# Layers 1 and 2 of a three-layer graph network: the maximum taken over the gathered rows alone, a node's own term added behind it, and the backward scans left out there

## The edit

The two scans of layers 1 and 2 work on different data, and the stages are cut in another way. `first_maxima` replaces `scan_forward(0)`. It makes all flags from two small matmuls for the whole edge list (is the next edge of the same source?), spreads them over the partitions by TensorE, and ScalarE writes them twice: as `same`, and as `reset`, which is 0 inside a run and -2^127 at its start. The scan is now `max(previous + reset, value)`. Only the last column of a run keeps the maximum; the others are set to zero. GpSimd issues the 100 look-ups in one sequence, straight into the table.
`layers` replaces `project` and `scan_forward` for both layers, in one stage without a barrier inside. It normalises in place, multiplies chunk by chunk with all chunks in rising order, stores the rows (VectorE copies them out of PSUM), then gathers and scans the gathered rows alone; TensorE adds up the own term, with a matmul of `hide` that puts -2^127 into all columns but the last of a run; VectorE adds the two, and ScalarE applies the relu and takes both sums. The order of the gathers is written out without a loop. The formulas of the coefficients are moved into a function and unchanged.

```diff
+BIG = 2.0 ** 127
-        run(scan_forward, 0)
-        for l in range(1, L):
-            run(project, l)
-            run(scan_forward, l)
+            run(first_maxima)
+            run(layers)
 # first_maxima, GpSimd: look-ups
-                g.tensor_copy(node[:, q, :], m.meta[:, bass.ds(c * 2, 2), M_DST]).then_inc(pi_ready, 1)
-                g.wait_ge(pi_ready, c + 1)
-                settle(g, m)
-                for u in range(2):
-                    g.indirect_dma_start(out=found[2 * q + u][:, :], out_offset=None, in_=m.node_table,
...
+            g.wait_ge(node_ready, 1)
+            for t in range(TILES):
+                g.indirect_dma_start(out=m.meta[:, t, M_POS:M_IN + 1].bitcast(I32), out_offset=None, in_=m.node_table,
+                                     in_offset=bass.IndirectOffsetOnAxis(ap=node[:, t:t + 1], axis=0)).then_inc(found, 16)
 # first_maxima, ScalarE: flags; VectorE: scan
+                a.activation(m.same[:, cols], ps[:, 4 + q, 0:CW], ACT.Copy)
+                a.activation(m.reset[:, cols], ps[:, 4 + q, 0:CW], ACT.Identity, bias=floor[:, :], scale=BIG).then_inc(flags_ready.sem, 1)
-                v.tensor_copy(krow[:, q, 0:1], krow[:, 1 - q, CW:CW + 1])
-                v.tensor_copy(krow[:, q, 1:1 + CW], ps[:, 4 + q, 0:CW]).then_inc(same_ready.sem, 1)
-                v.tensor_tensor(m.same[:, bass.ds(c * CW, CW)], krow[:, q, 1:1 + CW], krow[:, q, 0:CW], ALU.is_equal).then_inc(flags_ready, 1)
+                    last = v.tensor_tensor_scan(maxima[:, q % 2, h, :], m.reset[:, bass.ds(c * CW, CW)], ps[:, q, h * CW:h * CW + CW],
+                                                maxima[:, 1 - q % 2, h, CW - 1:CW], ALU.add, ALU.max)
 # layers, GpSimd
+                for c in range(CHUNKS):
+                    q = c % SLOTS
+                    if c >= SLOTS:
+                        g.wait_ge(val_ps[n].sem, val_ps[n].free(c, SLOTS))
+                    for u in range(2):
+                        g.indirect_dma_start(out=rows[:, 2 * q + u, :], out_offset=None, in_=m.projected,
+                                             in_offset=bass.IndirectOffsetOnAxis(ap=m.pidx[:, 2 * c + u:2 * c + u + 1], axis=0))\
+                         .then_inc(loaded[n][q], 16)
 # layers, ScalarE
+                        last = a.activation(m.feat[:, h, at(c)], m.feat[:, h, at(c)], ACT.Relu,
+                                            bias=m.coef[:, 1, h:h + 1], scale=m.coef[:, 0, h:h + 1])
...
+                        last = a.activation(m.feat[:, h, at(c)], summed[:, q % 2, h, :], ACT.Relu, accum_out=m.sums[:, 0, h, bass.ds(c, 1)])
...
+                        last = a.activation(junk[:, q % 2, h, :], m.feat[:, h, at(c)], ACT.Square, accum_out=m.sums[:, 1, h, bass.ds(c, 1)])
 # layers, TensorE
+                            last = pe.matmul(ps[:, q, u * D:u * D + D], m.feat[:, kh, at_u:at_u + P], m.wt[:, l, 0, kh, :],
+                                             start=(kh == 0), stop=(kh == 1))
...
+                    pe.matmul(ps[:, SLOTS + q, :].rearrange("p (h e) -> p h e", h=2), m.hide[:, :], both, start=True, stop=True)
+                    for h in range(2):
+                        for kh in range(2):
+                            last = pe.matmul(ps[:, SLOTS + q, h * CW:h * CW + CW], m.wt[:, l, 1, kh, h * P:h * P + P],
+                                             m.feat[:, kh, at(c)], start=False, stop=True, skip_group_check=True)
...
+                            last = pe.transpose(ps[:, q, h * CW + u * P:h * CW + u * P + P], rows[:, 2 * q + u, h * P:h * P + P], m.ident[:, :])
+                for c in range(CHUNKS):
+                    products(c, c % SLOTS, c // SLOTS)
+                pe.wait_ge(cout_ready, l)
+                staged(pe, CHUNKS, SLOTS, (3, own_part), (0, turn_values))
 # layers, VectorE
+                    v.tensor_copy(own[:, q, :, :].rearrange("p u k -> p (u k)"), ps[:, q, :]).then_inc(rows_ready[n].sem, 1)
...
+                        last = v.tensor_tensor_scan(maxima[:, q % 2, h, :], m.reset[:, bass.ds(c * CW, CW)], ps[:, q, h * CW:h * CW + CW],
+                                                    maxima[:, 1 - q % 2, h, CW - 1:CW], ALU.add, ALU.max)
...
+                    v.tensor_tensor(summed[:, q % 2, :, :], ps[:, SLOTS + q, :].rearrange("p (h e) -> p h e", h=2), maxima[:, q % 2, :, :],
+                                    ALU.add).then_inc(sum_ready[n].sem, 1)
...
+                staged(v, CHUNKS, SLOTS, (0, copy_rows))
+                staged(v, CHUNKS, SLOTS, (0, scan), (0, add_own))
```

More of the change, by code:

```diff
@@ L190, in program @@
         run(rank_and_layer0)
-        run(scan_forward, 0)
-        for l in range(1, L):
-            run(project, l)
-            run(scan_forward, l)
+        with ExitStack() as scans:
+            m.reset = scans.enter_context(nc.sbuf_tensor("reset", [P, EP + 1], BF16))
+            m.hide = scans.enter_context(nc.sbuf_tensor("hide", [P, P], BF16))
+            m.pidx = scans.enter_context(nc.sbuf_tensor("pidx", [P, TILES], I32))
+            run(first_maxima)
+            run(layers)
         run(all_nodes)
@@ L676, in _, with spread, coefficients @@
             staged(pe, CHUNKS, SLOTS, (0, values), (1, turn_features), (1, rank), (2, turn_one_hots))
-def scan_forward(nc, m, l):
+def spread(flags, t):
+    col = flags[:, bass.ds(t, 1)]
+    return bass.AP(tensor=col.tensor, offset=col.offset, ap=[col.ap[0], [0, P]])
+def coefficients(v, a_sem, m, l, t2, chain, var_ready, std_ready):
+    chain(v.tensor_reduce(t2[:, 0:2, :].rearrange("p a b -> p (a b)"), m.sums[:, :, :, :].rearrange("p a h c -> p (a h) c"),
+                          mybir.AxisListType.X, ALU.add))
+    chain(v.tensor_scalar(t2[:, 0:2, :], t2[:, 0:2, :], 1.0 / N, None, ALU.mult))
+    chain(v.tensor_tensor(t2[:, 2, :], t2[:, 0, :], t2[:, 0, :], ALU.mult))
+    v.tensor_tensor(t2[:, 3, :], t2[:, 1, :], t2[:, 2, :], ALU.subtract).then_inc(var_ready, 1)
+    v.wait_ge(std_ready, a_sem)
+    chain(v.reciprocal(t2[:, 5, :], t2[:, 4, :]))
+    chain(v.tensor_tensor(m.coef[:, 0, :], t2[:, 5, :], m.gam[:, l, :], ALU.mult))
+    chain(v.tensor_tensor(t2[:, 6, :], m.coef[:, 0, :], t2[:, 0, :], ALU.mult))
+    chain(v.tensor_tensor(m.coef[:, 1, :], m.bet[:, l, :], t2[:, 6, :], ALU.subtract))
+    return v.tensor_scalar(m.coef[:, 2, :], m.coef[:, 1, :], 0.0, None, ALU.max)
@@ L682, in scan_forward, with first_maxima @@
+def first_maxima(nc, m):
     sb, ps = m.sb, m.psum
-    sem = lambda n: m.sem(f"{n}_f{l}")
+    sem = lambda n: m.sem(f"{n}_f")
     SLOTS = 4
-    rows = sb("rows", [P, 2 * SLOTS, D], F32)
-    masked = sb("masked", [P, 2, 2, CW], F32)
+    rows = sb("rows_f", [P, 2 * SLOTS, D], F32)
+    maxima = sb("maxima_f", [P, 2, 2, CW], F32)
     junk = sb("junk_f", [P, 2, 2, CW], BF16)
-    t2 = sb("t2", [P, 8, 2], F32)
+    t2 = sb("t2_f", [P, 8, 2], F32)
+    keys = sb("keys_f", [P, TILES + 1], F32)
+    more = sb("more_f", [P, TILES], BF16)
+    moref = sb("moref_f", [P, TILES], F32)
+    up = sb("up_f", [P, P], F32)
+    wrap = sb("wrap_f", [P, P], F32)
+    floor = sb("floor_f", [P, 1], F32)
+    node = sb("node_f", [P, TILES], I32)
+    degrees = sb("degrees_f", [P, 2, TILES], F32)
@@ L689, in scan_forward @@
     loaded = [sem(f"loaded{q}") for q in range(SLOTS)]
-    meta_in, diag_ready, pi_ready, flags_ready, dve_own = (
-        sem(n) for n in ("meta_in", "diag_ready", "pi_ready", "flags_ready", "dve_own"))
-    masked_ready, var_ready, std_ready = (sem(n) for n in ("masked_ready", "var_ready", "std_ready"))
+    (meta_in, consts, keys_ready, next_ps, more_ready, node_ready, found, var_ready, std_ready, masked_ready,
+     degrees_ready, root_ready, dve_own) = (sem(n) for n in (
+         "meta_in", "consts", "keys_ready", "next_ps", "more_ready", "node_ready", "found", "var_ready", "std_ready", "masked_ready",
+         "degrees_ready", "root_ready", "dve_own"))
@@ L693, in scan_forward @@
     val_ps = Signal(sem("val_ps"), SLOTS - 1)
     scanned = Signal(sem("scanned"), SLOTS - 1)
-    values_used = scanned if l == 0 else Signal(sem("values_used"), SLOTS - 1)
+    more_ps = sem("more_ps")
     squared = Signal(sem("squared"), 1)
[L697 to L710, removed]
+    flags_ready = Signal(sem("flags_ready"), SLOTS - 1)
@@ L718, in load @@
                              m.sorted[bass.ds(c * CW, CW), C_E:C_E + D].rearrange("(u p) k -> p u k", p=P)).then_inc(loaded[q], 16)
-            if l == 0:
-                sp.dma_start(m.meta[:, :, :], m.sorted.rearrange("(t p) w -> p t w", p=P)[:, :, C_META:SW]).then_inc(meta_in, 16)
-                staged(sp, CHUNKS, SLOTS, (0, load))
+            sp.dma_start(m.meta[:, :, :], m.sorted.rearrange("(t p) w -> p t w", p=P)[:, :, C_META:SW]).then_inc(meta_in, 16)
+            staged(sp, CHUNKS, SLOTS, (0, load))
@@ L756, in _ @@
[L756 to L760, removed]
+            g.memset(up[:, :], 0.0)
+            g.memset(wrap[:, :], 0.0).then_inc(consts, 1)
+            g.memset(m.hide[:, :], 0.0).then_inc(consts, 1)
```

(220 more changed lines are left out.)

182 lines of the change are left out of this document (14 added, 168 removed).

## What the kernel has to compute

```python
# N = 50000 nodes, E = 12500 edges, D = 256 features
h = jnp.maximum(_layernorm(x), 0.0)
for l in range(3):                      # first block, on h
    xi, xj = h[src], h[dst]
    e = relu((xj - xi) @ thetas[l].T + xi @ phis[l].T)
    agg = segment_max(e, src, num_segments=N)
    agg = jnp.where(agg < -1e+30, 0.0, agg)      # nodes without an edge: 0
    mu, var = agg.mean(axis=0), agg.var(axis=0)
    h = relu((agg - mu) * rsqrt(var + 1e-5) * gammas[l] + betas[l])
x = x + h
...                                     # second block: messages along the edges, a linear layer on all nodes
```

## The kernel as it stood

| what | before |
|---|---|
| time, median of 3 runs | 2550.53 us |
| span of the profiled execution | 2553.7 us |
| PE (TensorE matmul) busy | 1898.3 us, 74% |
| PEld (TensorE weight load) busy | 1542.9 us, 60% |
| DVE (VectorE) busy | 1953.9 us, 77% |
| ACT (ScalarE) busy | 1144.1 us, 45% |
| POOL (GpSimd) busy | 1544.9 us, 60% |
| mean granted TensorE clock | 0.895 of full speed |

### Its profile

The page is one execution under the profiler, slowest core; times in us unless marked ns, Lnnn a source line. Parts: engine busy times, 40 slices in busy tenths (PEclk is TensorE's granted clock), DMA queues, the critical chain, the costliest instruction groups (busy, mean ns, idle before and its releaser), DMA issues. The chain is left out here.

```text
span 2553.7 us, 47614 instructions
## 1 busy us (share of the span) xinstructions
PE 1898.3 (74%) x10420; PEld 1542.9 (60%) x10420; DVE 1953.9 (77%) x6228; ACT 1144.1 (45%) x2705; POOL 1544.9 (60%) x1919
## 2 busy tenths in 40 slices
PE   2758788875770978878787799999957777757673
PEld 2347677664450657756676688888846666646553
DVE  3967777774992978989698899999959999953441
ACT  0024444442550664456444577777745555521110
POOL 0046667673765337733575788888846777736665
PEclk8979999997555999989999899999979999988876
DMA  2024334444330334423343688888853444436664
GB/s 56 0 77 133 129 128 137 134 134 92 99 91 3 104 107 88 90 71 111 94 89 72 213 275 280 278 279 278 279 184 121 142 142 144 144 100 138 129 130 72
DMA packets 223434, 342.45 MB, mean 134 GB/s; under 512 B 45337, under 2 KB 169966, under 8 KB 223386
## 3 DMA queue, kind: packets, MB, share of 16 engines
q1 hardware_dynamic: 168986, 225.61, 28.1%
q0 software_dynamic: 54400, 116.32, 17.6%
HBM read 186.04 MB, written 158.05 MB: 135 GB/s over the span
## 5 line engine op out<-in xcount | busy, mean ns | idle before, releaser
L1432 PE MATMUL banks<-upd,wt 128*128 128x256 f32 x1568 | 355.7, 380 | 0.0
L1432 PEld LDWEIGHTS banks<-upd,wt 128*128 128x128 f32 x1568 | 291.3, 191 | 35.8
L819 PE MATMUL banks<-big,wt 128*128 (+1 forms) x1600 | 241.8, 284 | 67.0 <-DMA rows<-projected,pidx 66.2
L935 DVE TENSOR_TENSOR_SCAN back_vals<-back_same,back_carry,back_vals 128x256 f32<-128x256 bf16 x300 | 268.0, 935 | 6.8 <-DVE back_carry L940 0.2
L819 PEld LDWEIGHTS banks<-big,wt 128*128 128x128 f32 x1600 | 214.5, 195 | 88.9 <-issue 60.5
L1355 POOL TENSOR_TENSOR xs<-xs,wt 128x512 f32<-128x512 f32 x196 | 244.7, 1266 | 23.0 <-DVE h_d L1456 23.0
L736 POOL DMA_INDIRECT rows<-projected,pidx x200 | 206.9, 1035 | 63.9 <-issue 55.1
L1541 POOL DMA_INDIRECT out<-big,idx_a x100 | 162.3, 1623 | 114.8 <-DMA out<-big,idx_a 51.8
L1575 PE MATMUL banks<-big 128*128 128x256 f32 x600 | 168.9, 451 | 72.6 <-DVE big L1598 72.6
L1041 PE MATMUL banks<-wt,xc_p 128*128 128x256 f32 x800 | 200.7, 396 | 19.9 <-ACT xc_p L1011 19.6
L1392 ACT ACTIVATE h_d<-h_d,nmr_d,rstd_d 128x256 f32<-128x256 f32 x392 | 203.3, 589 | 15.1 <-DVE nmr_d L1475 15.1
(11 more groups left out here) (223 smaller groups left out, 4835.0 us busy)
## 6 DMA issues: line engine op xcount, KB each, us to landing
xs<-in_x SPq DMA_DIRECT2D x98, 512.0 KB, 4.1
out<-xs SPq DMA_DIRECT2D x98, 512.0 KB, 3.0
projected<-rows_p SPq DMA_DIRECT2D x100, 256.0 KB, 2.1
rows<-sorted_edges SPq DMA_DIRECT2D x50, 256.0 KB
relations<-rel SPq DMA_DIRECT2D x100, 128.0 KB, 3.9
ld<-sorted_edges SPq DMA_DIRECT2D x50, 256.0 KB
ld<-relations SPq DMA_DIRECT2D x50, 256.0 KB
messages<-res SPq DMA_DIRECT2D x50, 256.0 KB, 2.2
```

What stands on the lines that cost most here:

```text
L819: pe.matmul(o[:, u * P:u * P + P], m.wt[:, l, 1, kh, h * P:h * P + P], m.feat[:, kh, bass.ds(c * CW + (1 + u * P), P)], start=(kh == 0), s ...
L935: last = v.tensor_tensor_scan(f, self.same[:, q, ::-1], f, self.carry[:, 1 - q, h, :], ALU.mult, ALU.max)
L1432: last = pe.matmul(ps[:, 4 + 2 * q + n // 2, (n % 2) * D:(n % 2) * D + D], hT[:, q, n, kh * P:kh * P + P], m.upd[:, kh, :], start=(kh == 0 ...
```

## On the chip

Run time went up by 9.2%.

The kernel after takes 2797.78 us (median of four runs, 2770.75 to 2809.04) against 2556.61 us of the kernel before in the same session (2549.43 to 2578.14). The ratio estimated from all runs is 1.0916, 95% interval 1.0864 to 1.0967 (the two medians alone give 1.094): slower by about 9%. The profiled execution of the kernel after took 2770.75 us, the fastest of its four; its span is 2769.0 us beside 2553.7 us.

A forecast was written before the change was run, and what follows sets the result against it. VectorE was taken to bound the first scan and the projection, GpSimd the later look-ups and the gathering. Minus 50 us in the first stage and minus 40 us in each layer, twice, made minus 130 us: 2420 us, range 2375 to 2465.

The forecast's parts named there:

- 2.75 us: Gathering half of each layer: gathers about 2.6 us a chunk, TensorE's own term and turns about as much; 138 us in all.
- the chunk before as 2.9 us: Gathering stage of the kernel before: GpSimd sets the pace, 43 instructions in 40 us, about 2.9 us a chunk.
- The rival that was named: Layers: TensorE held at half clock, gathering chunk about 5 us, 225 us more, about 2640 us; slower by over 2%: 0.03.
- The first stage: First scan with its look-ups: flags leave VectorE, 165 us expected where some 214 us were, minus 50 us.
- The look-ups: First stage, GpSimd: without copies 0.99 us plus some 0.3 us of issue each, 130 us behind the table's load.
- The products: Dense products of each layer, TensorE alone: four a chunk at 0.46 us, 1.85 us, 93 us for 50 chunks.
- two times 250 us: Each of the two layers: 250 us for 290 us, including 20 us for start, drain and coefficients; minus 40 us, twice.

## Afterwards

### Why the prediction was wrong

**The main cause.** The prediction said 2420 us, faster by 130 us, and the kernel came out at 2797.78 us. The gathering half of layers 1 and 2 takes 6.8 us a chunk of 256 edges because TensorE and VectorE work in turn and not together. For each chunk TensorE transposes the gathered rows (the turns) and multiplies the nodes' own features (the own term, with the hiding product, a matmul of `hide`, in front); VectorE scans the turned rows and adds the own term (the sum). TensorE is given the own term of chunk c+3 ahead of the turns of chunk c, and that own term waits for one of four PSUM buffers, which VectorE frees only with the sum of chunk c-1. The two engines thus wait for each other, in a ring. Turns (0.60 us), scans (1.39), sum (0.69) and own term (3.46 to the next turns) therefore follow one another, and with 0.68 us of gaps this is 6.82 us. With the own term issued two chunks ahead instead of three, and nothing else altered, the kernel took 2403.16 us; with the lead of three kept and the turns issued first it took 2397.74 us (the kernel before took 2553.45 us beside them).

**The step that failed.** The prediction put the gathering half at "2.75 us" a chunk, from 2.6 us of gathers and about as much of TensorE. That is the busy time of the busiest engine, and it is a lower bound: it holds only where each engine may run ahead of the others. The same work in another order does take 2.6 us, with TensorE at 38 of 40 us. The prediction read the diff for its amount of work, and did not follow which sum the new wait names and what stands in front of the turns. It could have been seen in the new kernel: lead three, four buffers, so the wait is for the chunk just one behind the one to be turned (the cut of the diff shows the lead and not the wait). Even at full clock one round of the ring takes 5.3 us, about twice the forecast chunk. The forecast also read the chunk before as 2.9 us from 43 instructions of GpSimd, three a chunk; those make 2.8 us, and nothing hangs on it.

**The rival that was named.** The strongest way to a slower kernel was said to be a TensorE at half clock, with 5 us a chunk and 2640 us; though it spoke of both halves of a layer, its price had the half clock in the gathering half alone. The clock did fall, but as a consequence: it is 1.00 in the dense products, and in the gathering half 0.50 in the own term behind each wait of 2.77 us. With the wait kept and unused bf16 products put into it, the clock was 1.00, a chunk took 5.32 us and the kernel 2640.55 us. So of the 395 us between the kernel after and the one with the lead of two, the half clock is 157 us by the medians (135 us by the profiled executions) and the ring itself 237 us (231 us); and with the lead of two the clock is 1.00 in the gathering half without any added products. That 2640 us stood in the forecast as well is a coincidence: it was meant for a half clock without a ring, and it was measured for a ring without a half clock. The Trainium skill, in "TensorE: Matmul & The Clock Gate", section "HAM oscillation — how this bites in real kernels", describes a loop whose wait in every pass sends the next burst back to half rate; the trace agrees, with 634 ns for the median record of the own term against 378 ns with the lead of two. The wait in that page's loop is for a DMA and longer, some 3 to 5 us in its drawing; here one of 2.77 us, for VectorE's sum, went with the half clock.

**The first stage was nearly right.** Forecast were 50 us less. Layers 1 and 2 start at 761.0 us instead of 824.2, so 63 us earlier, but some 9 us of that come from the sort in front, whose code is the same and which began its last rows at 609.1 instead of 618.0 us in these two traces. From there to the start of the layers it is 151.9 us instead of 206.2, 54 us less; with the lead of two, where the sort's last rows began at 617.6 us, it is 151.8 us again. The look-ups, issued in one sequence, run from 624.9 to 749.7 us, 1.26 us each (124.8/99), where about 1.3 was forecast, and the scans beside them end at about the same time, with flags and copies gone from VectorE.

**The products were right.** Forecast were 1.85 us a chunk and 93 us a layer at TensorE's pace. TensorE was busy for 175.3 us with the products of both layers, 1.75 us a chunk, 88 us a layer, at 40.00 of 40 us.

**The sum without the ring.** With the own term two chunks ahead, and so without the ring, the two layers take 474 us to their last sum (769.4 to 1243.9 us) where the forecast's two times 250 us made 500, and the kernel 2403 us where 2420 were forecast. All terms but one were thus close, and the one that failed turned 150 us of gain into 241 us of loss.

The Trainium skill, in "Perfetto Trace Analysis", section "Optimization Strategy", says that a gap repeating on the engine that should be saturated can mean too few buffers for the next tile. The trace shows such a gap, 2.77 us a chunk on TensorE; but here four buffers were enough: with the own term issued later, TensorE's waits for the sum went from 252.7 to 7.1 us without a fifth.

### What to carry to other kernels

The busiest engine's time per chunk is only a lower bound: for every wait in a software pipeline, write down which chunk it names, follow that chunk's work back to the waiting engine, and see whether it stands in front of or behind the wait in that engine's own order. With S buffers and a lead of S-1 (here four and three), work issued ahead of the current step waits for the step just before; a lead shorter by one, or issuing the current step first, opens the ring. In a profile such a ring shows as a stretch where every engine is idle for a large part (here 15 of 40 us or more), two of them name each other as releasers, and the time from one instruction to its next occurrence is the sum of the parts.

### What the runs showed of the hardware that had not been expected

With a wait of 2.77 us in each chunk of 6.8 us, TensorE was at half clock in the work right behind each wait: from the hiding product to the next turns it took 3.46 us instead of 1.96, and the clock's mean in the stretch was 0.76. Products whose results are never used, 2.35 us of bf16 work in that wait, kept the clock at 1.00 and made the kernel 157 us faster by the medians than it was without them (135 us by the profiled executions). The work taken off VectorE and GpSimd (245 and 140 us busy over the whole kernel) bought nothing in the gathering half while the ring stood: a chunk there took 6.8 us instead of 2.9.
